# One-hot selection of table rows: two float32r parts in place of three bf16 parts, with the last copies reordered

**Profile.** How to read it: one execution, slowest core, us unless ns; L and a number is a source line. 1 busy time by engine, 2 the same in 40 slices (tenths; PEclk the granted TensorE clock), 3 DMA queues, 4 the chain that set the end, 5 groups by cost and what they waited for, 6 DMA issues and landing times.

```text
span 110.7 us, 3611 instructions
## 1 busy us (share of the span) xinstructions
PE 101.6 (92%) x1573; PEld 68.1 (61%) x1573; DVE 64.7 (58%) x192; ACT 40.3 (36%) x59; POOL 68.9 (62%) x74
## 2 busy tenths in 40 slices
PE   5999999898988999998899999999999989939890
PEld 1334444353433546446689897889987979818870
DVE  3499999699699999999529800170000560064222
ACT  0600405216080343713667603438744040811420
POOL 0777777777777777777777777777767774000000
PEclk9999999999999999999999999999999999999998
DMA  2895999999999799817222112112111222000000
GB/s 38 257 253 153 241 276 219 260 284 219 212 192 223 180 248 256 228 41 216 67 67 58 47 52 55 47 47 76 52 53 47 64 59 58 6 0 6 0 0 0
DMA packets 7401, 13.46 MB, mean 122 GB/s; under 512 B 2474, under 2 KB 3890, under 8 KB 7385
## 3 DMA queue, kind: packets, MB, share of 16 engines
q1 hardware_dynamic: 4564, 8.28, 30.2%
q0 software_dynamic: 2240, 4.59, 16.4%
q10 hardware_dynamic: 580, 0.35, 1.0%
HBM read 13.21 MB, written 0.01 MB: 119 GB/s over the span
## 4 chain that ended last, share of the span: by engine, by line
PE 78%; DMA 10%; DVE 6%; issue 2%; ACT 2%; SPq 0%; ACTq 0%
PE p_hot L611 18%; PE p_h L611 11%; PE p_gram L651 11%; DMA raw<-table 10%; PE p_h L688 10%; PE p_h L717 7%; PE p_tr L633 7%; PE p_h L723 4%; PE p_h L670 3%; PE p_hot L723 3%; DVE onehot L482 2%; PE p_pair L676 2%; DVE rest L491 1%; PE p_hot L688 1%; ACT xt L338 1%
## 5 line engine op out<-in xcount | busy, mean ns | idle before, releaser
L310 POOL DMA_INDIRECT rows<-table,idx x54 | 53.6, 992 | 18.8 <-issue 16.2
L482 DVE TENSOR_SCALAR onehot<-idb,hot_row 125x512 bf16<-125x512 f16 (+1 forms) x64 | 22.6, 353 | 0.1
L503 DVE STREAM_TRANSPOSE zs<-p_gram 128x864 f32<-128x864 f32 (+4 forms) x10 | 6.4, 688 | 26.0 <-PE p_gram L651 22.7
L336 ACT COPY xt<-p_tr 128x512 f32<-128x512 f32 (+1 forms) x14 | 16.3, 1183 | 8.6 <-PE p_tr L633 8.5
L317 POOL DMA_INDIRECT rows<-stack,row x16 | 15.1, 943 | 4.9 <-issue 4.9
L651 PE MATMUL p_gram<-xt 128*27 128x27 f32 x1024 | 12.8, 192 | 2.8 <-DVE xt L333 1.9
L651 PEld LDWEIGHTS p_gram<-xt 128*27 128x27 f32 x1024 | 10.7, 104 | 6.6 <-issue 5.0
L491 DVE TENSOR_TENSOR rest<-raw 125x256 f32<-125x256 f32 x32 | 13.2, 413 | 2.2 <-DMA raw<-table 2.1
L338 ACT COPY xt<-p_hot 128x512 f32<-128x512 f32 (+1 forms) x6 | 6.1, 1012 | 19.5 <-PE p_hot L611 19.5
L491 DVE TENSOR_TENSOR low<-rest 125x256 bf16<-125x256 f32 x32 | 13.1, 411 | 0.0
L611 PE MATMUL p_hot<-onehot,raw 125*128 125x512 bf16 (+1 forms) x48 | 11.4, 359 | 1.2 <-DVE onehot L482 1.2
(11 more groups left out here) (58 smaller groups left out, 102.6 us busy)
## 6 DMA issues: line engine op xcount, KB each, us to landing
raw<-table SPq DMA_DIRECT2D x9, 448.0 KB
rows<-table,idx POOLq DMA_INDIRECT x54, 6.1
idb<-ids_half SPq DMA_DIRECT2D x2, 384.0 KB, 11.6
w1s<-w SPq DMA_DIRECT2D x3, 234.0 KB
w1s<-w SPq DMA_DIRECT2D x1, 512.0 KB, 11.0
w2s<-w SPq DMA_DIRECT2D x1, 512.0 KB
raw<-table SPq DMA_DIRECT2D x9, 52.0 KB
raw<-table SPq DMA_DIRECT2D x2, 224.0 KB
```

Of the source, the lines that this page charges most:

```text
L310: pool.indirect_dma_start(rows[:, ROW0[t] + j, :], None, tables[TABLES[j]], bass.IndirectOffsetOnAxis(ap=idx[:, t, j : j + 1], axis=0),).t ...
L336: return copy(dst, bank[:, 0 : size * P].rearrange("d (f b) -> d f b", f=size))
L482: nc.vector.tensor_scalar(onehot[i % 2][:, k, cols], idb[0:HP, i, cols], hot_row[:, k : k + 1], None, ALU.is_equal).then_inc(s_onehot, 1)
```

**Starting point.**

- time, median of 3 runs: 113.16 us (112.21 to 115.37)
- the profiled execution's own time: 112.55 us
- its span in the profile: 110.7 us, granted TensorE clock 0.997 of full speed
- TensorE busy: 101.6 us (92%)
- VectorE, ScalarE, GpSimd busy: 64.7, 40.3, 68.9 us
- L482 one-hot, VectorE, 64 instructions: 22.6 us, mean 353 ns
- L491 `rest` and `low`, VectorE, 32 each, 256 elements: 13.2 and 13.1 us, means 413 and 411 ns
- L611 selection, matmuls from `raw`, `rest`, `low` into `p_hot`, 48 each: 11.4, 9.6, 9.6 us
- DMA share between 14 and 44 us: 0.90 to 1.06 of 16 engines
- DMA share between 56 and 92 us: 0.17 to 0.23

**Reference program.**

```python
e = jnp.stack([tbl_0[ids[:, 0]], ..., tbl_25[ids[:, 25]]], axis=1)      # 512 x 26 x 128
combined = jnp.concatenate([dense[:, None, :], e], axis=1)              # 512 x 27 x 128
interactions = jnp.einsum('bfd,bgd->bfg', combined, combined)
z = jnp.concatenate([dense, interactions[:, iu, ju]], axis=1)           # iu, ju: triu, k=1
h = jnp.concatenate([z, dense], axis=1)                                 # 512 x 607
h = jnp.maximum(h @ W_top1 + b_top1, 0.0)                               # 607 x 512
h = jnp.maximum(h @ W_top2 + b_top2, 0.0)                               # 512 x 256
y = h @ W_top3                                                          # 256 x 1
```

**Modification.** A word of a hot table is split into two float32r parts of 12 bits instead of three bf16 parts. ScalarE writes the upper part (a copy that rounds to float32r, `upper`), VectorE writes the word less the upper part (`lower`), and the one-hot matrices are float32r too. A table takes 2 x 8 matmuls. A `raw` buffer is loaded again when VectorE has made the lower part. The `keep_warm` matmuls of the first place are dropped, those of the second are 12 of 64 columns. At the end, VectorE's copy of group (3, 3) stands before `results_out(2)`, and two layer-2 matmuls of tile 2 stand behind the last transposes.

```diff
@@ -26,7 +26,7 @@
 HP = HOT_ROWS // HR
 HALVES = [slice(0, HR // 2), slice(HR // 2, HR)]
 HA = HP // 16 * 16
-STEPS = 3 * HR
+STEPS = 2 * HR
 RAWS = 3
 LANDED = 32
 SPREAD = [2, 4, 7, HOT]
@@ -64,7 +64,7 @@
 PIECES = [(0, PF, 0), (PF + 1, F, PF + 1), (F, SECOND_END, 0), (SECOND_END, ZROWS, SECOND_END - F)]
 PIECES_READ = [1, 3, 4]
 
-KEEP_WARM = 24, 27
+KEEP_WARM = 12
 
 
 AFTER_HOT = [[], [("group", 0, 0)], [("group", 0, 1)], [("dense",)], [("group", 0, 2)], [("group", 0, 3), ("group", 0, 4)], []]
@@ -134,6 +134,7 @@
 
 def build(nc, dense, ids, cells, stack, hot_ids, hot_rows, tables, w1, w2, b2, w3, packed, out, ids_half):
     fp32, bf16, fp16, i32 = mybir.dt.float32, mybir.dt.bfloat16, mybir.dt.float16, mybir.dt.int32
+    f12 = mybir.dt.float32r
     ALU = mybir.AluOpType
     ACT = mybir.ActivationFunctionType
 
@@ -147,11 +148,6 @@
 
         def sem(name):
             return ctx.enter_context(nc.semaphore(name))
-
-        def top(x):
-
-
-            return x.bitcast(bf16)[..., 1::2]
 
         idx = sb("idx", [P, T, NT], i32)
         cell = sb("cell", [P, 2, 2 * DUOS], i32)
@@ -173,9 +169,10 @@
         ids16 = sb("ids16", [HOT - 2, B], fp16)
         idb = sb("idb", [P, HOT, B], fp16)
         raw = [sb(f"raw{i}", [HP, HR, D]) for i in range(RAWS)]
-        rest = [sb(f"rest{i}", [HP, HR, D]) for i in range(2)]
-        low = [sb(f"low{i}", [HP, HR, D], bf16) for i in range(2)]
-        onehot = [sb(f"onehot{i}", [HP, HR, B], bf16) for i in range(2)]
+
+        high = [sb(f"high{i}", [HP, HR, D], f12) for i in range(2)]
+        low = [sb(f"low{i}", [HP, HR, D], f12) for i in range(2)]
+        onehot = [sb(f"onehot{i}", [HP, HR, B], f12) for i in range(2)]
 
         idle = sb("idle", [P, 512], bf16)
         zs = sb("zs", [P, ZROWS * QS])
@@ -229,7 +226,7 @@
         s_clear = sem("s_clear")
         s_w1d = sem("s_w1d")
 
-        s_rest = sem("s_rest")
+        s_high = sem("s_high")
         s_low = sem("s_low")
         s_onehot = sem("s_onehot")
         s_tr = sem("s_tr")
@@ -286,7 +283,7 @@
             w1_pairs = w1[2 * D :, :].rearrange("(c p) n -> p c n", p=KP)
             w2_rows = w2.rearrange("(k p) n -> p k n", p=P)
             for i in range(RAWS, HOT):
-                sp.wait_ge(s_tr, hot_done(i - RAWS))
+                sp.wait_ge(s_low, 2 * (i - RAWS + 1))
                 load_hot(i)
                 if i == RAWS:
                     sp.dma_start(w1s[:, 0:2, :], w1[0 : 2 * D, :].rearrange("(k p) n -> p k n", p=D)).then_inc(s_w1d_in, 16)
@@ -356,6 +353,17 @@
                     nc.scalar.copy(xd[:, :, :], p_items[BANKS[n]][:, :].rearrange("d (t b) -> d t b", b=P))
                 copy_out(nc.scalar.copy, n).then_inc(s_act, 1)
 
+            def upper(i):
+
+                if i:
+                    act.wait_ge(*raw_landed(i))
+                if i >= 2:
+                    act.wait_ge(s_tr, hot_done(i - 2))
+                for h, half in enumerate(HALVES):
+                    if i == 0:
+                        act.wait_ge(s_first_raw[h], LANDED)
+                    nc.scalar.copy(high[i % 2][:, half, :], raw[i % RAWS][:, half, :]).then_inc(s_high, 1)
+
             def pick(t, c, end):
 
                 z = zs[:, :]
@@ -385,8 +393,11 @@
                     nc.scalar.activation(h1[:, n, :], p_h1[:, n * P : (n + 1) * P], ACT.Relu,
                                          bias=b1s[:, n : n + 1]).then_inc(s_h1, 1)
 
+            upper(0)
+            upper(1)
             for i in range(EARLY):
                 copy_here("hot", i)
+                upper(i + 2)
                 for item in AFTER_HOT[i]:
                     copy_here(*item)
             act.wait_ge(s_small, 16)
@@ -395,6 +406,7 @@
             copy_here("group", 1, 1)
             copy_here("group", 1, 2)
             copy_here("hot", 7)
+            upper(9)
             copy_here("group", 1, 3)
             pick(0, 0, PC)
             copy_here("group", 1, 4)
@@ -458,39 +470,32 @@
                     nc.vector.tensor_scalar(onehot[i % 2][:, k, cols], idb[0:HP, i, cols], hot_row[:, k : k + 1], None,
                                             ALU.is_equal).then_inc(s_onehot, 1)
 
+            def lower(i, part):
+
+                words = raw[i % RAWS][:, part, :]
+                return nc.vector.tensor_sub(low[i % 2][:, part, :], words, high[i % 2][:, part, :].bitcast(fp32))
+
             def split(i):
 
-                if i:
-                    dve.wait_ge(*raw_landed(i))
                 for h, half in enumerate(HALVES):
-                    if i == 0:
-                        dve.wait_ge(s_first_raw[h], LANDED)
-                    words = raw[i % RAWS][:, half, :]
-                    nc.vector.tensor_sub(rest[i % 2][:, half, :], words, top(words)).then_inc(s_rest, 1)
-                for h, half in enumerate(HALVES):
-                    dve.wait_ge(s_rest, 2 * i + h + 1)
-                    words = rest[i % 2][:, half, :]
-                    nc.vector.tensor_sub(low[i % 2][:, half, :], words, top(words)).then_inc(s_low, 1)
+                    dve.wait_ge(s_high, 2 * i + h + 1)
+                    lower(i, half).then_inc(s_low, 1)
 
             def mixed(i):
 
-                parts = raw[i % RAWS], rest[i % 2], low[i % 2]
                 dve.wait_ge(s_idb[sum(i >= start for start in SPREAD) - 1], 16)
                 dve.wait_ge(s_tr, hot_done(i - 2))
                 cols = hot_columns(i)
                 for k in range(HR):
                     nc.vector.tensor_scalar(onehot[i % 2][:, k, cols], idb[0:HP, i, cols], hot_row[:, k : k + 1], None,
                                             ALU.is_equal).then_inc(s_onehot, 1)
-                    level, quarter = divmod(k, 4)
-                    part = slice(2 * quarter, 2 * quarter + 2)
-                    if k == 0:
-                        dve.wait_ge(*raw_landed(i))
-                    if level:
-                        dve.wait_ge(s_rest, 2 * i + quarter // 2 + 1)
-                    words = parts[level][:, part, :]
-                    last = nc.vector.tensor_sub(parts[level + 1][:, part, :], words, top(words))
-                    if quarter % 2:
-                        last.then_inc(s_low if level else s_rest, 1)
+                    quarter, odd = divmod(k, 2)
+                    if odd:
+                        if k % (HR // 2) == 1:
+                            dve.wait_ge(s_high, 2 * i + k // (HR // 2) + 1)
+                        last = lower(i, slice(2 * quarter, 2 * quarter + 2))
+                        if quarter % 2:
+                            last.then_inc(s_low, 1)
 
             def turn_gram(t):
 
@@ -547,8 +552,8 @@
             turn_gram(2)
             results_out(1)
             copy_here("group", 3, 1)
+            copy_here("group", 3, 3)
             results_out(2)
-            copy_here("group", 3, 3)
 
             turn_gram(3)
             dve.wait_ge(s_pt, T + 1)
@@ -591,8 +596,6 @@
                 cols = hot_columns(i)
                 if a == 0:
                     bank_free(n)
-                    if i:
-                        pe.wait_ge(*raw_landed(i))
                 for step in range(a, b):
                     j, k = divmod(step, HR)
                     h = k // (HR // 2)
@@ -601,14 +604,9 @@
                     elif step == 0:
                         pe.wait_ge(s_onehot, HR * (i + 1))
                     if k % (HR // 2) == 0:
-                        if j == 0 and i == 0:
-                            pe.wait_ge(s_first_raw[h], LANDED)
-                        elif j == 1:
-                            pe.wait_ge(s_rest, 2 * i + h + 1)
-                        elif j == 2:
-                            pe.wait_ge(s_low, 2 * i + h + 1)
-                    part = top(raw[i % RAWS][:, k, :]) if j == 0 else top(rest[i % 2][:, k, :]) if j == 1 else low[i % 2][:, k, :]
-                    last = nc.tensor.matmul(p_items[BANKS[n]][:, cols], part, onehot[i % 2][:, k, cols],
+                        pe.wait_ge(s_low if j else s_high, 2 * i + h + 1)
+                    part = low if j else high
+                    last = nc.tensor.matmul(p_items[BANKS[n]][:, cols], part[i % 2][:, k, :], onehot[i % 2][:, k, cols],
                                             start=step == 0, stop=step == STEPS - 1)
                 if b == STEPS:
                     through(last, "hot", i)
@@ -720,7 +718,7 @@
 
             def keep_warm(bank, count, columns=512):
                 for _ in range(count):
-                    nc.tensor.matmul(bank[:, 0:columns], idle[:, 0:P], idle[:, 0:columns], start=True, stop=True)
+                    nc.tensor.matmul(bank[0 : min(columns, P), 0:columns], idle[:, 0 : min(columns, P)], idle[:, 0:columns], start=True, stop=True)
 
             pe.wait_ge(s_idle, 1)
             keep_warm(p_h1, WARM[0])
@@ -743,20 +741,20 @@
             select(7, 0, HR)
             for part in range(GRAM_PARTS):
                 gram(0, part)
```

(24 more changed lines are left out.)

**Predicted.** TensorE bounds the kernel until the last hot table is selected, then GpSimd's gathers set the floor: last products near 96 instead of 99.76 us, unchanged 11 us tail, 3.7 us off the span less some late waits: 109.5 us (106.3 to 113.3).

**After the run.** The kernel now needs 2.4% more time.

The changed kernel took 116.28 us (median of 4 runs, 115.53 to 117.6), against 113.98 us for the kernel before: a ratio of 1.0243 [1.0132, 1.0354]. Run once more with the experiments it took 116.69 us against 112.94 us, 1.0407 [1.0295, 1.0519]. It is slower, by 2.4% and 4.1%. The profiled execution took 117.02 us, with a span of 115.2 us. Ratios compare fast executions alone (within 1.5% of their kernel's fastest), so they are not the quotients of the medians, and the execution profiled here lies just outside these. A second trace of the changed kernel, of an execution of 116.39 us, has 60.2 us for the gathers of the first tiles and the last one issued at 98.65 us, where the trace read here has 61.6 and 100.02 us.

The account below looks back on a forecast made before the run.

Parts of the forecast that it names:

- the start of the floor: End of kernel: last gather issued at 91.83 us, landing at least 2.4 us later, so last products not before 94.5 to 95 us.
- which this change leaves alone: GpSimd's gathers: claimed untouched by the change, with the last one still issued at 91.83 us.
- last products 4.2 us behind that gather: End of kernel: floor of 94.5 to 95 us plus about 0.5 us transpose and 0.5 us copy, near 96 us.
- a tail of 11 us: After the last products start: the remaining 11 us of the kernel stay unchanged.
- float32r at the pace of bf16: TensorE's table selections: 16 matmuls in 3.47 us instead of 24 in 5.20 us; some 14 us less TensorE altogether.
- The slower pace: Rival in TensorE's selections: float32r at half bf16's pace, 6.9 us per table, about 121 us; slower overall had chance 0.11.
- one-hots of 0.6 us: Smaller risk on VectorE: one-hots at 0.6 us each would make it the bound of the first half; no separate chance.
- The end of tables 0 to 6: Hot-table selections: paced by the tables' transfers (11.15 us where DMA is full), ending near 39 us instead of 49.36.
- The reordering at the end: End of kernel: makes last products near 96 us reachable, against 99.76 us when they waited for VectorE's copy at 98.78.
- The lost clock: Smaller risk: TensorE idles for gathers and loses its clock in the tail; no size or separate chance given.

**Why the prediction was wrong.**

The main cause of the loss: GpSimd issues the 70 gathers one after the other and the last of them sets the end, and VectorE's writes of float32r one-hots hold those gathers up. The 54 gathers of the first tiles went from 53.6 to 61.6 us (60.2 in a second trace), the last was issued at 100.02 us (98.65) instead of 91.83 us, and the execution became 116.28 us long. With the one-hots of all tables but one left out (two columns of each still written), and all else as in the changed kernel, the 54 gathers took 54.4 us, the last left at 92.94 us and the kernel took 109.77 us, on a chip where the kernel before took 113.21 us. With only the copies at the end reordered in the kernel before, the last gather left at 93.44 us, so 92.94 us is as early as with the bf16 one-hots.

- **The step that failed** was the start of the floor, the earliest time at which the last products can begin: it was counted from GpSimd's gathers, "which this change leaves alone", with the last issued at 91.83 us as before. They share no semaphore and no buffer with the hot tables; the prediction gives no other reason for leaving them as they were. The runs showed a coupling through VectorE instead, and the last gather was issued at 100.02 us. What was counted from there was right: last products 4.2 us behind that gather (near 96 us) and a tail of 11 us came out as 4.2 us (100.02 to 104.21) and 11.0 us (104.21 to 115.2). So the prediction of 109.5 us was in effect one for undisturbed gathers. That the kernel took 109.77 us with the one-hots left out fits, though this also frees VectorE.
- **How the end hangs on the gathers.** From the issue of the last gather to the end of the span it took 15.2 us in the changed kernel (100.02 to 115.2), 15.9 when it was run again (98.65 to 114.6), 15.5 with idle matmuls added (100.56 to 116.1), 16.4 with another operation for the one-hots (108.28 to 124.7), 15.0 with the one-hots left out (92.94 to 107.9) and 15.8 in the kernel before with the end reordered (93.44 to 109.2). The last gather moved over 15 us, and the end moved with it. In the kernel before it was 18.9 us: there TensorE was the later one, and 8.2 us of delay cost only 4.5 us of span, because the reordering and TensorE's shorter list had made room.
- **What holds GpSimd up.** In the kernel before, writing the one-hots as float32r instead of bf16, and nothing else, took the gathers from 0.96 to 1.15 us, with single one-hots between subtractions. In the changed kernel, where two one-hots stand together, they took mostly 1.1 to 1.65 us; with eight together (tables 0 and 1) 1.28 us, and 2.48 us where the long subtractions of those tables came in between (once 4.47 us, in the run with idle matmuls). Without the one-hots such a subtraction of 512 elements still brought a gather to 1.99 and 1.94 us; these two are about 2 us. Of the 8.0 us that the 54 gathers gained, leaving the one-hots out gave back 7.2 us. With the compare written as an operation with two tensor inputs the gathers took 1.02 us beside runs of eight, 1.35 us beside pairs with a subtraction between them, and one took 6.50 us. So beside the float32r one-hots the gathers took 1.15 us on average and more, instead of 0.94; the traces show the delay, and no run shows by which mechanism VectorE causes it. That an operation with two tensor inputs would leave GpSimd alone was an assumption, and the runs showed otherwise: gathers were held up beside the long subtractions, which have two such inputs (1.99 us), and beside the compare with two inputs (up to 6.50 us).
- **float32r at the pace of bf16** was right: eight matmuls of 512 columns took 1.85 us, 0.23 us each against 0.217. The slower pace that was named as the strongest way to a loss, half of that, did not occur, nor did one-hots of 0.6 us (475 ns).
- **The end of tables 0 to 6** came at 45.9 us, not near 39 (before 49.36): ScalarE waited 16.5 us for tables to land, and the weight loads of the selections into one bank waited 4.2 us for one-hots. With the one-hots left out it came at 43.9 us, with 18.9 us of waits for tables, so the transfers are most of it. It shows no cost at the end, which followed the gathers.
- **The reordering at the end** was rightly taken to make the floor reachable: alone in the kernel before it moved the last products from 99.76 to 98.22 us, though the last gather left 1.6 us later there, and the kernel took 111.59 against 112.94 us, with ranges that overlap.
- **The lost clock**, named as a smaller risk, came about (a granted clock of 0.57 of full speed from 60 to 64 us, after 3.1 us of waiting for rows) and cost nothing that shows: with 124 idle matmuls the clock was full there (1.00) and the time was 116.71 against 116.69 us.

Open: why the 1.15 us of single one-hots become 1.26 to 1.34 us on average (two traces, 6 to 46 us) in the changed kernel. Its one-hots stand in longer runs, which fits, but no run changed their arrangement alone. Open too is whether the type itself or the longer writes that come with it (475 against 374 ns) hold the gathers up.

**What to carry to other kernels.**

When a change takes work off the busiest engine, follow the next chain to its source and ask what feeds it: here a row of gathers had about 3 us of slack (18.9 against 15 to 16.4 us from the last one to the end), part of it opened by the change itself, and a larger delay in its first half came out at the end. Here an engine slowed another with no semaphore between them (8.0 us over 54 gathers, of which 7.2 us came back without the one-hots), so a new type or form of a VectorE operation has to be costed for GpSimd's gathers too, not only by its own duration. Two things that overlap in a trace are only a hint; leaving the suspected writes out settled it in one run, while replacing them by another operation brought a new cost of the same kind.

**What was unexpected of the hardware.**

- bf16 one-hots of 512 columns left gathers at 0.959 us on average, bf16 one-hots of 256 columns brought five of them to about 1.3 us in the kernel before, and float32r ones of 512 columns brought them to 1.15 us on average in the kernel before and to 1.43 us in the changed one. How much a gather lost went with the form and the spacing of the writes; why is open.
- VectorE's float32 subtractions held gathers up where they had 512 elements (1.99 and 1.94 us) and hardly where they had 256 (0.94 us); in the kernel before, subtractions of 512 elements, whose second input is the bf16 upper half of the same words, left the gathers beside them at 0.94 us (one took 1.10 us with the end reordered). Why is open.
- A float32r one-hot of 512 columns took VectorE 475 ns, against 374 ns for a bf16 one (both between other work), though it writes twice the bytes.
